# Weight bound from a Gram product on TensorE, rotation tables in two transfers, new order lists

## The diff under test

The bound comes from another quantity. In place of the sum of absolute values of a partition's weights, TensorE adds up the products of each block of 128 weight columns with itself (a Gram matrix, 32 products of 128x128, in four jobs `gr`), on the upper 16 bits of the float32 weights read as bf16. VectorE takes the largest value of each row, `flip` and `spread` take the largest of all as before, and GpSimd takes its square root. The query tables come in two transfers, one for the late half of the tokens (with the key tables) and one for the early half. All four order lists are new; between the first key stacking and the first scores, the `idle` jobs hold 3 matmuls instead of 12, and ahead of it 11 instead of 9.

```diff
-CONST = {"cos_q": S, "sin_q": S, "cos_k": P, "sin_k": P, "ones_rows": 1}
+CONST = {"cos_k": P, "sin_k": P, "cos_B": S // 2, "sin_B": S // 2, "ones_rows": 1}
+CONST_A = {"cos_A": S // 2, "sin_A": S // 2}
...
 TENSOR_ORDER = """
-idle.0.2 xt.B q.B r.B xt.A k v r.A q.A idle.0.7 K.0 pr.B.0 pr.B.1 K.1 M.0.0 M.0.1 M.0.2 idle.0.3 pr.B.2 pr.B.3 M.0.3 pr.B.4
-M.0.4 M.0.5 pr.B.5 pr.B.6 M.0.6 pr.B.7 M.0.7 idle.0.6 M.1.0 pr.A.0 M.1.1 pr.A.1 M.1.2 M.1.3 pr.A.2 M.1.4 idle.0.2 M.1.5 pr.A.3
-M.1.6 M.1.7 idle.0.1 pr.A.4 flip M.2.0 pr.A.5 pr.A.6 spread pr.A.7 T.0 M.2.1 M.2.2 M.2.3 T.1 S.0.3.0 M.2.4 M.2.5 S.0.3.1 M.2.6
-S.0.0.0 S.0.0.1 M.2.7 S.0.1.0 M.3.0 M.3.1 S.0.1.1 S.0.2.0 M.3.2 T.2 S.0.2.1 M.3.3 S.1.3.0 M.3.4 S.1.3.1 M.3.5 S.1.0.0 M.3.6
-S.1.0.1 M.3.7 S.1.1.0 M.4.0 S.1.1.1 M.4.1 S.1.2.0 V.0.0 V.0.1 T.3 M.4.2 S.1.2.1 M.4.3 S.2.2.0 S.2.2.1 M.5.0 S.2.0.0 M.5.1
...
+idle.0.2 idle.0.7 xt.B q.B xt.A r.B k q.A r.A idle.0.3 v idle.0.6 K.0 pr.B.0 pr.B.1 idle.0.2 K.1 M.0.0 M.0.1 idle.0.1 M.0.2
+pr.B.2 pr.B.3 pr.B.4 M.0.3 pr.B.5 M.0.4 pr.B.6 M.0.5 M.0.6 pr.B.7 pr.A.0 pr.A.1 M.0.7 pr.A.2 M.1.0 pr.A.3 pr.A.4 M.1.1 pr.A.5
+M.1.2 T.0 M.1.3 pr.A.6 M.1.4 pr.A.7 M.1.5 M.1.6 S.0.3.0 S.0.3.1 M.1.7 S.0.0.0 M.2.0 S.0.0.1 M.2.1 S.0.1.0 M.2.2 S.0.1.1 M.2.3
+T.1 S.0.2.0 M.2.4 S.0.2.1 M.2.5 gr.0 M.2.6 S.1.3.0 M.2.7 gr.1 S.1.3.1 M.3.0 M.3.1 S.1.0.0 S.1.0.1 gr.2 gr.3 M.3.2 M.3.3 S.1.1.0
+S.1.1.1 M.3.4 M.3.5 flip V.0.0 spread V.0.1 T.2 M.3.6 S.1.2.0 M.3.7 S.1.2.1 M.4.0 S.2.2.0 M.4.1 S.2.2.1 S.2.0.0 M.4.2 M.4.3
...
 SCALAR_ORDER = """
-xc.B xc.A q0.B k0 vv k1 q1.B Kl.0 q0.A pr.B.0 pr.B.1 Kl.1 q1.A pr.B.2 pr.B.3 pr.B.4 pr.B.5 pr.B.6 ws.0 ws.1 pr.B.7 pr.A.0 ws.2
-pr.A.1 ws.3 pr.A.2 pr.A.3 pr.A.4 pr.A.5 pr.A.6 mT.0 pr.A.7 mT.1 E.0.3.0 E.0.3.1 E.0.0.0 E.0.0.1 E.0.1.0 E.0.1.1 E.0.2.0 E.0.2.1
...
+xc.B xc.A k0 q0.B k1 q1.B vv Kl.0 q0.A pr.B.0 pr.B.1 Kl.1 pr.B.2 pr.B.3 q1.A pr.B.4 pr.B.5 pr.B.6 pr.B.7 pr.A.0 pr.A.1 pr.A.2
+pr.A.3 pr.A.4 pr.A.5 mT.0 pr.A.6 pr.A.7 E.0.3.0 E.0.3.1 E.0.0.0 E.0.0.1 E.0.1.0 mT.1 E.0.1.1 E.0.2.0 E.0.2.1 E.1.3.0 E.1.3.1
...
 VECTOR_ORDER = """
-q2.A M.0.5 M.0.6 M.0.7 M.1.0 M.1.1 M.1.2 M.1.3 M.1.4 M.1.5 cut.0 wm M.1.6 wtop M.1.7 wsc M.2.0 cut.1 M.2.1 M.2.2 M.2.3 M.2.4
-M.2.5 M.2.6 M.2.7 cut.2 M.3.0 M.3.1 M.3.2 M.3.3 M.3.4 M.3.5 M.3.6 M.3.7 cut.3 M.4.0 M.4.1 M.4.2 M.4.3 cut.4 M.5.0 M.5.1 M.5.2
-M.5.3 lo.0 cut.5 M.6.0 lo.1 M.6.1 cut.6 on.0 M.7.0 M.7.1 cut.7 lo.2 x1.0 on.1 lo.3 x2n.0 x1.1 on.2 x2n.1 lo.4 x1.2 lg.0 x2n.2
...
+M.0.4 M.0.5 M.0.6 M.0.7 M.1.0 cut.0 M.1.1 M.1.2 M.1.3 M.1.4 M.1.5 M.1.6 M.1.7 M.2.0 cut.1 M.2.1 M.2.2 M.2.3 M.2.4 M.2.5 M.2.6
+M.2.7 M.3.0 M.3.1 wm M.3.2 M.3.3 M.3.4 wtop M.3.5 cut.2 wsq M.3.6 M.3.7 wsc M.4.0 cut.3 M.4.1 M.4.2 M.4.3 cut.4 M.5.0 M.5.1
+M.5.2 M.5.3 cut.5 M.6.0 M.6.1 cut.6 M.7.0 on.0 M.7.1 cut.7 lo.0 x1.0 on.1 x2n.0 lo.1 x1.1 on.2 x2n.1 lo.2 lo.3 lo.4 x1.2 on.3
...
             sp.dma_start(con[:], consts).then_inc(con_in, 16)
+            sp.dma_start(con_a[:], consts_a).then_inc(con_a_in, 16)
...
+            def weights_root():
+                pool.wait_ge(x_read[0], filled("spread"))
+                pool.first(g.tensor_tensor(w_root[:], w_square[:], half[:], ALU.pow)).then_inc(root_done, 1)
...
-            def flip():
-                pe.wait_ge(all_done, 1)
-                if free("flip"):
-                    pe.wait_ge(x_read[0], free("flip"))
+            def gram(c):
+                pe.wait_ge(gu_in, 16)
+                if free(f"gr.{GRAM - 1}"):
+                    pe.wait_ge(x_read[0], free(f"gr.{GRAM - 1}"))
                 else:
                     pe.wait_ge(done["qs.A"], 1)
+
+                upper = gu_s[:].rearrange("p e w f -> p (e w f)").bitcast(BF16).rearrange("p (n two) -> p n two", two=2)[:, :, 1]
+                blocks = 2 * E // GRAM
+                for k in range(blocks * c, blocks * (c + 1)):
+                    last = pe.first(mm(x_bank[0][:, 0:P], upper[:, cols(k)], upper[:, cols(k)], start=(k == 0), stop=(k == 2 * E - 1)))
+                if c == GRAM - 1:
+                    last.then_inc(x_fill[0], 1)
+
+            def flip():
+                pe.wait_ge(x_read[0], max(free("flip"), filled(f"gr.{GRAM - 1}")))
...
-            def sum_weights(c):
-                act.wait_ge(gu_in, 16)
-
-                q = slice(4 * c, 4 * c + 4)
-                act.alone()
-                a.activation(gu_hi[:, q].rearrange("p e w f -> p (e w f)"), gu_s[:, q].rearrange("p e w f -> p (e w f)"), ACT.Abs,
-                             accum_out=w_sum[:, c:c + 1]).then_inc(sum_done, 1)
...
-            def weights_sum():
-                dve.wait_ge(sum_done, 4)
-                dve.first(v.tensor_reduce(w_all[:], w_sum[:], AX_X, ALU.add)).then_inc(all_done, 1)
+            def weights_largest():
+                dve.wait_ge(x_fill[0], filled(f"gr.{GRAM - 1}"))
+                dve.alone()
+                dve.first(v.tensor_reduce(w_all[:], x_bank[0][:, 0:P], AX_X, ALU.max)).then_inc(x_read[0], 1)
...
-            def weights_scale():
-
+            def weights_square():
                 dve.wait_ge(x_fill[0], filled("spread"))
                 dve.alone()
-                dve.first(v.tensor_scalar(w_inv[:], x_bank[0][:, 0:1], TINY, 1.0 / W_TOP, ALU.max, ALU.mult)).then_inc(x_read[0], 1)
-                dve.wait_ge(x_read[0], filled("spread"))
+                dve.first(v.tensor_scalar(w_square[:], x_bank[0][:, 0:1], TINY, None, ALU.max)).then_inc(x_read[0], 1)
```

More of the change, by code:

```diff
@@ L49 @@
 X_TOP, W_TOP = 4096.0, 60000.0
-TINY = 1.0e-28
+TINY = 1.0e-36
 TWO_ONES = float(np.uint32(0x3F803F80).view(np.float32))
-CONST = {"cos_q": S, "sin_q": S, "cos_k": P, "sin_k": P, "ones_rows": 1}
+CONST = {"cos_k": P, "sin_k": P, "cos_B": S // 2, "sin_B": S // 2, "ones_rows": 1}
+CONST_A = {"cos_A": S // 2, "sin_A": S // 2}
 WARM = 11
@@ L67 @@
-S.1.0.1 M.3.7 S.1.1.0 M.4.0 S.1.1.1 M.4.1 S.1.2.0 V.0.0 V.0.1 T.3 M.4.2 S.1.2.1 M.4.3 S.2.2.0 S.2.2.1 M.5.0 S.2.0.0 M.5.1
-S.2.0.1 M.5.2 S.2.1.0 S.2.1.1 M.5.3 S.3.2.0 M.6.0 M.6.1 S.3.2.1 S.3.0.0 S.3.0.1 T.4 V.0.2 V.0.3 T.5 S.3.1.0 S.3.1.1 M.7.0
-S.4.1.0 S.4.1.1 V.1.0 T.6 V.1.1 S.4.0.0 oT.0 S.4.0.1 S.5.1.0 M.7.1 S.5.1.1 onT.0 V.1.2 S.5.0.0 S.5.0.1 y.0 S.6.0.0 oT.1 S.6.0.1
-T.7 V.2.0 onT.1 V.2.1 y.1 x2.0 S.7.0.0 S.7.0.1 idle.3.2 oT.2 idle.3.7 onT.2 idle.3.3 x2.1 y.2 V.3.0 lg.0 U.0.0 G.0.0 oT.3 U.1.0
@@ new lines @@
+S.2.0.1 S.2.1.0 T.3 V.0.2 V.0.3 T.4 S.2.1.1 M.5.0 M.5.1 S.3.2.0 M.5.2 S.3.2.1 S.3.0.0 M.5.3 S.3.0.1 M.6.0 S.3.1.0 M.6.1 M.7.0
+S.3.1.1 S.4.1.0 S.4.1.1 T.5 V.1.0 T.6 V.1.1 S.4.0.0 oT.0 S.4.0.1 M.7.1 S.5.1.0 S.5.1.1 onT.0 V.1.2 S.5.0.0 y.0 S.5.0.1 S.6.0.0
+oT.1 S.6.0.1 T.7 V.2.0 onT.1 S.7.0.0 x2.0 V.2.1 y.1 S.7.0.1 idle.3.2 oT.2 idle.3.7 idle.3.3 onT.2 x2.1 V.3.0 y.2 U.0.0 G.0.0
+U.1.0 oT.3 U.2.0 G.1.0 lg.0 onT.3 G.2.0 x2.2 y.3 G.3.0 U.3.0 U.0.1 G.0.1 lg.2 G.1.1 U.1.1 lg.1 idle.4.5 x2.3 idle.4.2 U.2.1
@@ L75 @@
+U.3.1 G.2.1 U.0.2 lg.3 G.3.1 G.0.2 U.1.2 idle.4.4 rT.0 U.2.2 G.1.2 U.3.2 G.2.2 U.4 rT.1 U.5 bi.0 bi.1 G.3.2 rT.2 G.4 rT.3 bi.2
+bi.3 D.0 G.5 D.1 G.6 D.2 U.6 D.3 U.7 G.7 G.8 D.4 U.8 G.9 D.5 U.9 G.10 U.10 D.6 D.7 U.11 D.8 G.11 U.12 G.12 D.9 U.13 D.10 G.13
+U.14 D.11 G.14 D.12 U.15 G.15 D.13 D.14 D.15
 """.split()
 SCALAR_ORDER = """
-xc.B xc.A q0.B k0 vv k1 q1.B Kl.0 q0.A pr.B.0 pr.B.1 Kl.1 q1.A pr.B.2 pr.B.3 pr.B.4 pr.B.5 pr.B.6 ws.0 ws.1 pr.B.7 pr.A.0 ws.2
-pr.A.1 ws.3 pr.A.2 pr.A.3 pr.A.4 pr.A.5 pr.A.6 mT.0 pr.A.7 mT.1 E.0.3.0 E.0.3.1 E.0.0.0 E.0.0.1 E.0.1.0 E.0.1.1 E.0.2.0 E.0.2.1
@@ new lines @@
+E.1.0.0 E.1.0.1 E.1.1.0 E.1.1.1 mT.2 E.1.2.0 E.1.2.1 E.2.2.0 E.2.2.1 E.2.0.0 mT.3 E.2.0.1 E.2.1.0 mT.4 E.2.1.1 E.3.2.0 E.3.2.1
+E.3.0.0 E.3.0.1 E.3.1.0 oc.0 E.3.1.1 mT.5 E.4.1.0 mT.6 E.4.1.1 E.4.0.0 E.4.0.1 E.5.1.0 onT.0 E.5.1.1 oc.1 E.5.0.0 E.5.0.1
+E.6.0.0 mT.7 E.6.0.1 E.7.0.0 onT.1 x2.0 oc.2 E.7.0.1 x2.1 onT.2 oc.3 RU.0.0 RG.0.0 RU.1.0 RU.2.0 RG.1.0 onT.3 x2.2 RG.2.0 lexp.0
+RG.3.0 RU.3.0 RG.0.1 RU.0.1 RG.1.1 RU.1.1 x2.3 RU.2.1 RU.3.1 RG.2.1 RU.0.2 RG.3.1 RU.1.2 lexp.1 RG.0.2 RU.2.2 RU.3.2 lexp.2
@@ L87 @@
+RG.1.2 RG.2.2 lexp.3 rT.0 rT.1 GL.0 rT.2 rT.3 GL.1 RG.3.2 GL.2 RG.4 GL.3 RU.4 GL.4 RG.5 RU.5 RG.6 GL.5 RU.6 RG.7 RU.7 GL.6 RU.8
+RG.8 GL.7 GL.8 RG.9 RU.9 GL.9 RG.10 RU.10 RU.11 GL.10 RG.11 GL.11 RG.12 GL.12 RU.12 RU.13 RG.13 RU.14 GL.13 RG.14 GL.14 RU.15
+RG.15 GL.15
 """.split()
 VECTOR_ORDER = """
-st.B av.B st.A xn.B av.A xn.A qc.B qs.B qa.B kc ka ql.B kl qc.A k2 qs.A q2.B qa.A Kh.0 ql.A Kh.1 M.0.0 M.0.1 M.0.2 M.0.3 M.0.4
-q2.A M.0.5 M.0.6 M.0.7 M.1.0 M.1.1 M.1.2 M.1.3 M.1.4 M.1.5 cut.0 wm M.1.6 wtop M.1.7 wsc M.2.0 cut.1 M.2.1 M.2.2 M.2.3 M.2.4
@@ L96 @@
-AC.14 AD.13 AC.15 AD.14 AD.15
+st.B av.B st.A av.A xn.B xn.A qc.B qs.B qa.B kc ka qc.A kl ql.B k2 qs.A q2.B qa.A Kh.0 ql.A Kh.1 M.0.0 M.0.1 M.0.2 M.0.3 q2.A
+M.0.4 M.0.5 M.0.6 M.0.7 M.1.0 cut.0 M.1.1 M.1.2 M.1.3 M.1.4 M.1.5 M.1.6 M.1.7 M.2.0 cut.1 M.2.1 M.2.2 M.2.3 M.2.4 M.2.5 M.2.6
+M.2.7 M.3.0 M.3.1 wm M.3.2 M.3.3 M.3.4 wtop M.3.5 cut.2 wsq M.3.6 M.3.7 wsc M.4.0 cut.3 M.4.1 M.4.2 M.4.3 cut.4 M.5.0 M.5.1
```

(87 more changed lines are left out.)

9 lines of the change are left out of this document (removed).

## The computation

```python
x = x + attention(layernorm(x), wq, wk, wv, wo)      # x: (8, 512, 128), 16 heads, 4 key heads, head size 8, causal, rotary
x = x + ffn(layernorm(x), ...)

# ffn: 16 experts, 4 of them chosen for a token, all computed
logits = x @ router_w + router_b
topv, topi = jax.lax.top_k(logits, 4); topw = softmax(topv)
gu = jnp.einsum('th,ehf->tef', x, gate_up_proj) + gate_up_bias
gate = jnp.minimum(gu[..., ::2], 7.0); up = jnp.clip(gu[..., 1::2], -7.0, 7.0)
act = (up + 1.0) * gate * sigmoid(1.702 * gate)
expert_out = jnp.einsum('tei,eih->teh', act, down_proj) + down_bias
out = jnp.einsum('te,teh->th', scores, expert_out)
```

## The kernel as it stood

| | |
|---|---|
| time, median of 3 runs | 113.02 us (112.31 to 113.19) |
| profiled execution: time, span of the slowest core | 112.75 us, 111.1 us |
| spans of the 8 cores | 109.8 to 111.1 us |
| PE / DVE / ACT / POOL busy | 100.7 / 89.2 / 83.7 / 58.6 us |
| chain that ended last | PE 54%, DVE 26%, ACT 8%, issue 6% |

### Its profile

The page is one execution under the profiler, slowest core; times in us unless marked ns, Lnnn a source line. Parts: engine busy times, 40 slices in busy tenths (PEclk is TensorE's granted clock), DMA queues, the critical chain, the costliest instruction groups (busy, mean ns, idle before and its releaser), DMA issues.

```text
span 111.1 us, 2236 instructions; the slowest of 8 cores (109.8 to 111.1 us)
## 1 busy us (share of the span) xinstructions
PE 100.7 (91%) x750; PEld 63.0 (57%) x750; DVE 89.2 (80%) x262; ACT 83.7 (75%) x173; POOL 58.6 (53%) x70
## 2 busy tenths in 40 slices
PE   4957979999999999999899998889999999999840
...
GB/s 48 145 288 339 319 326 246 219 0 3 0 0 6 0 0 0 6 0 3 0 0 0 0 6 0 3 0 0 6 0 0 0 3 0 0 0 9 0 0 94
DMA packets 2604, 5.74 MB, mean 52 GB/s; under 512 B 656, under 2 KB 2080, under 8 KB 2336
## 3 DMA queue, kind: packets, MB, share of 16 engines
...
...
HBM read 5.33 MB, written 0.26 MB: 50 GB/s over the span
## 4 chain that ended last, share of the span: by engine, by line
PE 54%; DVE 26%; ACT 8%; issue 6%; DMA 2%; POOL 1%; DVEq 0%; POOLq 0%; ACTq 0%
PE ps_s L617 11%; DVE negmax L922 9%; PE ps_s L545 7%; PE ps_o L559 7%; DVE acc L1014 5%; PE ps_m L670 4%; DVE acts L1002 3%; PE ps_m L519 3%; PE ps_x L670 3%; ACT glu L780 3%; PE ps_o L625 3%; ACT low L789 2%; DMA X<-x 2%; PE ps_m L517 2%; PE ps_o L670 2%
## 5 line engine op out<-in xcount | busy, mean ns | idle before, releaser
L417 POOL TENSOR_SCALAR low<-low 128x512 f32<-128x512 f32 x16 | 24.6, 1540 | 10.2 <-ACT low L789 9.4
L402 POOL TENSOR_SCALAR_AFFINE_SELECT probs<-probs 128x512 f32<-128x512 f32 x16 | 9.9, 636 | 28.4 <-ACT probs L745 28.4
L617 PE MATMUL ps_s<-x2hl,gu_hi 128*128 128x512 f16 (+2 forms) x96 | 21.0, 309 | 0.7 <-ACT low L789 0.2
L745 ACT ACTIVATE probs<-ps_s 128x512 f32<-128x512 f32 x40 | 21.0, 614 | 0.8 <-PE ps_s L545 0.5
L922 DVE TENSOR_REDUCE negmax<-ps_m 128x1 f32<-128x512 f32 (+3 forms) x30 | 18.0, 633 | 1.3 <-PE ps_m L519 1.3
L789 ACT ACTIVATE low<-ps_s,up_b,w_neg 128x512 f32<-128x512 f32 (+2 forms) x24 | 15.5, 652 | 0.7 <-PE ps_s L617 0.4
L780 ACT ACTIVATE glu<-ps_s,gate_b,w_neg 128x512 f32<-128x512 f32 (+2 forms) x24 | 15.2, 649 | 0.5 <-PE ps_s L617 0.5
L617 PE MATMUL ps_s<-x2hl,gu_lo 128*128 128x512 f16 (+2 forms) x48 | 14.5, 308 | 0.0
L1002 DVE SCALAR_TENSOR_TENSOR acts<-low,glu 128x512 f32<-128x512 f32 x16 | 12.8, 808 | 1.2 <-ACT glu L794 1.2
L392 POOL TENSOR_SCALAR gu_hi<-gu_s,w_scale 128x512 f16<-128x512 f32 x8 | 13.4, 1677 | 0.2
L545 PE MATMUL ps_s<-Qs,Ks 128*128 128x512 bf16 x40 | 13.5, 381 | 0.0
...
## 6 DMA issues: line engine op xcount, KB each, us to landing
...
```

Of the source, the lines that this page charges most:

```text
L417: pool.first(g.tensor_scalar(low[:, e % RING], low[:, e % RING], 2 * LIMIT, None, ALU.min)).then_inc(clip_done, 1)
L617: last = pe.first(mm(bank[:, at], w[:, e, which, :], x2hl[:, xp, at], start=(k == 0), stop=(k == 2)))
L745: act.first(a.activation(probs[:, slot(t, j), kk, half, :], ps_s[:, s % SCORE_BANKS, :], ACT.Exp)).then_inc(exp_done, 1)
```

## Forecast, written ahead of the run

The prediction took TensorE as full where the change acts. Its terms, -1.1 (idle matmuls) + 2.1 (Gram) - 0.3 (table wait) - 1.0 (attention waits) = -0.3 us, gave 112.7 us, range 111.0 to 114.2.

## Measured

Run time went down by 1.2%.

The kernel after took 111.45 us (median of 4 runs, 111.41 to 111.49), the kernel before 113.03 us on the same chip (112.31 to 113.19): a ratio of 0.988, 95% interval 0.984 to 0.991. It is faster by 1.2%. Runs in which one die of four cores ran over 1% behind the other at a lower clock, or over 1.5% above the fastest of their kernel, are left out of every ratio.

A forecast was written before the change was run, and what follows sets the result against it.

The forecast's parts named there:

- The step that failed: the start: Start of the kernel: the table in two parts ends at most a 0.70 us wait, of which 0.3 us counted as gain.
- TensorE is full, so the 4 us off ScalarE are mostly reordering: Attention: removing 4.2 us of sums from ScalarE starts the first exponential some 4 us earlier, mostly reordering and not gain.
- 32 Gram products add 1.9 to 3.1 us, I take 2.1: TensorE: 32 Gram products of 128 columns at 0.06 to 0.10 us each add 1.9 to 3.1 us, 2.1 taken.
- Nine idle matmuls fewer, 1.1 us, and 1.0 us of waits in attention: Key stacking to first scores: nine fewer idle matmuls save 1.1 us; a fuller start of attention saves 1.0 us of waits.
- The experts' stage keeps its work: Experts' stage: its work stays the same, with no term in the sum.
- The slower side that the prediction named: Each Gram product costs 0.10 us or more, unhidden, the later bound delays the weight split, and the kernel takes 114.4 us.
- Within 1%: Whole kernel: time after within 1% of before, chance 0.43; faster by over 1% had 0.33, slower by over 1% 0.24.

## Review

### Why the prediction was right in direction and range, and where its sum was wrong

**The main cause is the start.** The kernel after was faster by 1.2%, 111.45 against 113.03 us, because its slowest core no longer runs at half TensorE clock (1.2 of 2.4 GHz) for a part of the first 16 us. In the profiled execution of before, cores 1 and 5 were granted 1.2 GHz from 12 to 14 us, stacked their keys at 14.2 and 14.5 us where the others did at 13.2 to 13.4, and ended at 111.0 and 111.1 us where the others ended at 109.8 to 110.2. After, no core was cut, and the slowest ended at 109.9 us. With the start alone put back into the kernel after, its order on three engines and its 9 idle matmuls for 18, 8 of 10 runs had a core with a mean granted clock of 0.985 or less (called cut here) and the kernel took 112.56 us, a ratio of 1.000 (0.996 to 1.004) to before: no gain was left to see. With the new order alone put into the kernel before, 3 of 10 runs had one and it took 111.89 us (0.994, 0.990 to 0.998), against 17 of 25 runs and 112.67 us of before on that chip. The kernel after had none in 4 runs, and two variants of it with the same start, one with a single Gram product and one with a weight split moved, none in 14. What the cut itself costs is seen in the kernel before alone: on two chips, ten runs of it without a cut core took 111.64 to 112.14 us, and the 28 with one 112.59 us or more. Only the 0.2 to 0.7 us from the former to the 111.45 us of after are left for the rest of the change and for small differences in when keys are stacked.

**What the old start does to the clock.** TensorE waited in it for the second half of the tokens (0.43 us on VectorE's normalization, then 0.47 us on ScalarE's copy), and was busy 1.09 us of the 2 us from 8 to 10. Such gaps were on uncut cores too. What told them apart is how soon they had finished the first 11 matmuls, 4.05 and 3.91 us against 4.27 to 4.88 us on the six others. It held in two more executions with the old start, the kernel after with that start and the one with the Gram in the old lists: over the three, five of the six cores that needed 4.13 us or less were cut, and none of the 18 that needed 4.19 us or more. The sixth, done in 3.91 us and as idle from 8 to 10 us, kept its clock, so these two signs aren't enough together. The new order transposes the second half of the tokens before the swapped queries and closes these two gaps: busy 1.49 to 1.96 us from 8 to 10. With it, three runs of ten were still cut in the kernel before. The Trainium skill, "TensorE: Matmul & The Clock Gate", section "What's actually happening", says that a monitor sets the clock by how busy the engine has been lately, with two states of 1.2 and 2.4 GHz, and that its watch isn't aligned with the kernel's start. The traces agree with the two states, 0.50 and 1.00 of 2.4 GHz, and a watch that isn't aligned fits with cores and runs of one program that differ; why a given core is cut is argued here, not shown. Seven idle matmuls more ahead of the old start also helped (4 of 10 runs cut), but took back about 0.35 us where nothing was cut, 112.42 us in all (0.998, 0.995 to 1.001). The kernel after without those seven was cut in one run of four and took 111.05 to 111.24 us in the others, 0.3 us less than with them.

**The step that failed: the start.** The prediction gave the start 0.3 us, for a wait of 0.70 us on the rotation table, and took the page's core as it stood, without a term for its clock. The start was worth 1.1 us on the slowest core, nearly four times as much, and the clock brought it: keys were stacked at 14.5 us before and 13.4 after, and at 13.2 to 13.4 on the uncut cores of before. The wait on the table was worth 0.1 us at most: with the tables in two transfers and the start put back it was 0.21 us or less on every core, where seven cores of before waited 0.38 to 1.09 us, and yet keys were stacked at 13.2 to 13.3 us, as on the uncut cores of before. The signs were in the profile of before: a clock of 0.980 on the very core that the page shows, with a neighbour of the same program 1.1 us faster.

**"TensorE is full, so the 4 us off ScalarE are mostly reordering": held.** The first exponential moved up by 4.2 us on a core that was not cut (29.27 to 25.11 us, forecast 4) and the end by 0.3; on the slowest core it was 5.1 and 1.2 us, with the clock in both. With the Gram in place of the sums and the old lists, attention became 1.9 us longer and the kernel 1.4% slower (1.014, 1.009 to 1.019), with ScalarE idle 0.7 to 1.6 us at a time, waiting for TensorE. The exchange by itself, at that place in the lists, is a loss.

**"32 Gram products add 1.9 to 3.1 us, I take 2.1": nearly.** They took 0.057 us each from start to start, 1.8 us in all. The Trainium skill, "TensorE: Matmul & The Clock Gate", section "Wait — 56ns, not 53.3ns?", gives 55.6 ns from start to start for 128 columns at full clock; this trace agrees to 2 ns, with weights read at every second bf16 value. What they cost in time depends on the lists: 1.9 us in the old ones, 1.0 us in the new ones, where leaving out 31 of the 32 brought 110.39 us.

**"Nine idle matmuls fewer, 1.1 us, and 1.0 us of waits in attention": too small, and the first was only moved.** The new lists were worth 3.0 us in attention, 47.5 us instead of 50.5 with the Gram in both. Against the Gram's 1.9 that leaves 1.1 us. But the nine idle matmuls stand ahead of key stacking now, 18 there instead of 9, where the prediction counted two more. On uncut cores keys were stacked no later for it (12.5 to 13.4 us against 13.2 to 13.4), since the new order made room; without seven of them they were stacked at 12.2 to 13.0 us.

**"The experts' stage keeps its work": true, and yet 0.8 us longer.** From its first product to the end it took 48.1 us before and 48.9 after. The new lists leave one gate product of 0.65 us until after the first down product, and the stretch from there to the last down product grew by 0.9 us. GpSimd got a second weight split in that stage, since the bound comes later. With that split moved to an earlier place in the stage this stretch fell by 0.2 us, the one ahead of it rose by 0.35, and the stage took 49.1 us; what the stage takes without it is not shown. Nor is it shown why the first stretch stayed within 0.1 us though the gate product had left it. Behind the start the balance is 0.2 to 0.3 us of gain, where the prediction's terms came to 0.0.

**The slower side that the prediction named didn't come.** A product took 0.057 us and not 0.10, and the later bound cost at most the 0.2 us of the split. Its 114.4 us also lay outside the prediction's own range.

**In sum:** 112.7 us was forecast, 111.45 measured, inside the range of 111.0 to 114.2 but not the likeliest case. "Within 1%" had the largest chance, and the measured ratio lies at 1.2%. For all but the start the sum was right to 0.3 us, with several terms off that cancelled. That the time fell inside the range is owed to its width: the largest part of the gain, the clock, was no term of the sum.
